# Second attention of a two-layer block: value products per head pair, feature-major, with denominators from summed probabilities

**Profile.** How to read it: one execution, slowest core, us unless ns; L and a number is a source line. 1 busy time by engine, 2 the same in 40 slices (tenths; PEclk the granted TensorE clock), 3 DMA queues, 4 the chain that set the end, 5 groups by cost and what they waited for, 6 DMA issues and landing times.

```text
span 144.4 us, 2424 instructions; the slowest of 8 cores (142.4 to 144.4 us)
## 1 busy us (share of the span) xinstructions
PE 120.9 (84%) x846; PEld 90.0 (62%) x846; DVE 89.0 (62%) x290; ACT 71.4 (49%) x147; POOL 64.3 (45%) x89
## 2 busy tenths in 40 slices
PE   6968699668885977959569899999998868899993
PEld 2434445556653956845456688989996355688663
DVE  1579959774689598976998329021304659566651
ACT  3021223645441244756696779977775058833210
POOL 8624505689949326563729204885110306800000
PEclk9999879999999999999999999999999999999999
DMA  5899799700000000000000000000000000000001
GB/s 141 189 334 325 245 338 267 276 0 0 2 0 1 5 0 0 2 2 5 0 0 0 0 0 5 0 0 0 5 0 0 0 0 5 0 2 2 0 0 36
DMA packets 2236, 7.89 MB, mean 55 GB/s; under 512 B 560, under 2 KB 1248, under 8 KB 1840
## 3 DMA queue, kind: packets, MB, share of 16 engines
q1 hardware_dynamic: 1888, 7.64, 16.9%
q10 hardware_dynamic: 336, 0.10, 0.3%
HBM read 7.61 MB, written 0.13 MB: 54 GB/s over the span
## 4 chain that ended last, share of the span: by engine, by line
PE 43%; DVE 30%; ACT 7%; issue 7%; POOL 5%; DMA 5%; SPq 1%; DVEq 0%; POOLq 0%
PE PS L653 9%; DMA s_RW<-rows 5%; PE PS L522 4%; DVE s_X L1292 4%; PE PS L757 4%; DVE s_stat L1183 3%; DVE s_nrm L1198 3%; PE PS L455 3%; PE PS L457 3%; PE PS L456 2%; PE PS L707 2%; PE PS L708 2%; POOL s_rstd L1008 2%; DVE s_mv L1190 2%; PE PS L673 1%
## 5 line engine op out<-in xcount | busy, mean ns | idle before, releaser
L1008 POOL TENSOR_TENSOR s_rstd<-s_ve,s_mhalf 128x2 f32<-128x2 f32 x14 | 10.0, 712 | 21.2 <-DVE s_ve L1193 20.9
L907 ACT ACTIVATE s_pr<-PS,s_shift,s_rnk 128x256 f32<-128x256 f32 x32 | 16.2, 562 | 4.0 <-PE PS L708 3.9
L468 PE MATMUL PS<-s_idle_src 128*128 128x512 f16 x55 | 15.9, 435 | 1.2 <-DVE s_idle_src L1073 1.2
L653 PEld LDWEIGHTS PS<-s_vt,s_pr 128*128 128x128 f32 x128 | 15.8, 191 | 1.0 <-issue 0.2
L653 PE MATMUL PS<-s_vt,s_pr 128*128 128x65 f32 x128 | 16.4, 271 | 0.0
L1023 POOL TENSOR_TENSOR s_nnk<-s_ssk,s_mhalf 128x8 f32<-128x8 f32 x4 | 6.9, 1724 | 11.8 <-DVE s_ssk L1320 11.7
L843 ACT ACTIVATE s_er<-PS,s_slab 128x256 f32<-128x256 f32 x16 | 7.4, 470 | 7.9 <-PE PS L457 7.9
L468 PEld LDWEIGHTS PS<-s_idle_src 128*128 128x128 f16 x55 | 5.7, 108 | 8.1 <-issue 3.4
L930 ACT ACTIVATE s_er<-PS 128x256 f32<-128x256 f32 x17 | 6.5, 384 | 7.6 <-PE PS L457 6.6
L1002 POOL TENSOR_TENSOR s_gbuf<-s_gbuf 128x512 f16<-128x512 f32 (+1 forms) x9 | 9.9, 1105 | 0.7
L455 PE MATMUL PS<-s_xh,s_gbuf 128*128 128x256 f16 x34 | 9.3, 274 | 0.6 <-ACT s_er L930 0.4
(11 more groups left out here) (251 smaller groups left out, 315.2 us busy)
## 6 DMA issues: line engine op xcount, KB each, us to landing
s_gbuf<-slab SPq DMA_DIRECT2D x1, 2176.0 KB, 18.7
s_slab<-slab SPq DMA_DIRECT2D x1, 1360.0 KB, 21.6
s_slab<-slab SPq DMA_DIRECT2D x1, 1024.0 KB, 13.1
s_slab<-slab SPq DMA_DIRECT2D x1, 768.0 KB, 8.8
s_RW<-rows SPq DMA_DIRECT2D x1, 532.0 KB, 7.4
s_slab<-slab SPq DMA_DIRECT2D x1, 516.0 KB, 10.3
s_slab<-slab SPq DMA_DIRECT2D x1, 404.0 KB, 4.4
s_X<-x SPq DMA_DIRECT2D x2, 128.0 KB, 3.8
```

Of the source, the lines that this page charges most:

```text
L468: mm(to, idle_src[:, 0:P], idle_src[:, :], start=True, stop=True)
L653: last = mm(PV[g][t][:, h % HG * DV:(h % HG + 1) * DV], both(pr[:, n % SLOTS, :], j)[:, tile(t)], vt[:, 2 * kp + j, h, :], start=False, st ...
L907: last = nc.scalar.activation(both(pr[:, k % SLOTS, :], j), both(SIM[SIM_BANK[k]], j), ACT.Exp, bias=shift[:, :], scale=rnk[:, hf, t, hd:h ...
L1008: g.tensor_tensor(rstd[:, s, :], ve[:, s, :], mhalf[:, 0:NT], ALU.pow).then_inc(rstd_ready[s], 1)
```

**Old kernel.**

- time, median of 3 runs: 147.35 us (147.31 to 148.22)
- the profiled execution's own time: 146.48 us
- its span (slowest core): 144.4 us
- busy in the span: TensorE (PE): 120.9 us, 84%
- busy: VectorE (DVE): 89.0 us, 62%
- busy: ScalarE (ACT): 71.4 us, 49%
- busy: GpSimd (POOL): 64.3 us, 45%

**Reference program.**

```python
# per sample: x is (M=32 rows of ctx), latents is (512, 128); 8 heads of 64
x = layer_norm(x, ln_x_w, ln_x_b); latents = layer_norm(latents, ln_l_w, ln_l_b)
q = latents @ Wq
k, v = split(concatenate([x, latents], axis=1) @ Wkv)
q, k, v = map(to_heads, (q, k, v))
q = l2norm(q) * q_scale; k = l2norm(k) * k_scale
sim = einsum('bhid,bhjd->bhij', q, k) * 8.0          # masked on the 32 ctx columns
attn = softmax(sim, axis=-1)
out = einsum('bhij,bhjd->bhid', attn, v)
return layer_norm(out.reshape(b, m, 512) @ Wo, ln_o_w, ln_o_b)
```

**Modification.** The values become the stationary operand (128 keys x 64 features of a head) and the probabilities the moving one (256 queries). The two heads of a pair write the two halves of the partitions of one PSUM tile, so the result is feature-major, as the product with `Wo` wants it: `arow`, the turning and its copies are gone. The column of ones is gone too: VectorE adds up the probabilities of each head pair in SBUF, and TensorE multiplies the sums by a matrix of ones, which gives each denominator on all 64 partitions of its head. VectorE takes the reciprocal of a 128 x 256 tile per pair and multiplies. The last pair's denominators are made from its probabilities directly.

```diff
+            def values_context(pairs):
+                pe.wait_ge(exp_done, 1)
+                for p in pairs:
+                    for i in range(2):
+                        g = (2 * p + i) // HG
+                        if p == 0:
+                            mm(rows_of_head(OT_BANKS[0], i), idle_src[:, 0:D1], idle_src[:, :], start=True, stop=False)
+                        mm(rows_of_head(own_half(p), i), vc[:, 2 * p + i, :], pc[:, g * SH:(g + 1) * SH],
+                           start=(p > 1), stop=False)
+
+            def values(q):
+                kp, p = divmod(q, PAIRS)
+                pe.wait_ge(exp_done, 2 * q + 3)
                 for j in range(2):
-                        last = mm(PV[g][t][:, h % HG * DV:(h % HG + 1) * DV], both(pr[:, n % SLOTS, :], j)[:, tile(t)],
-                                  vt[:, 2 * kp + j, h, :], start=False, stop=(n == GROUP_END[g] and j == 1))
+                    for i in range(2):
+                        last = mm(rows_of_head(own_half(p), i), vt[:, 2 * kp + j, 2 * p + i, :], probs(q, i, j),
+                                  start=False, stop=(p > 0 and kp == 1 and j == 1))
                 last.then_inc(pv_done, 1)

-            def turn_group(g):
...
+            def denominators(p):
+                if p > 0 and p < PAIRS - 1:
+                    pe.wait_ge(rden_ready, p)
+                for i in range(2):
+                    g, own = divmod(2 * p + i, HG)
+                    mm(rows_of_head(den_of(p), i), own_rows[:, own, :], pc[:, g * SH:(g + 1) * SH], start=True, stop=False)
+                pe.wait_ge(dsum_done, PAIRS + p + 1 if p < PAIRS - 1 else PAIRS)
+                for i in range(2):
+                    last = mm(rows_of_head(den_of(p), i), ones64[:, :], dsum(p)[:, i * SH:(i + 1) * SH], start=False,
+                              stop=(p < PAIRS - 1))
+                if p < PAIRS - 1:
+                    last.then_inc(den_psum, 1)
+
+            def last_pair():
+                q, p = 2 * PAIRS - 1, PAIRS - 1
+                for i, j, ready, value in ((0, 0, exp_done, 2 * q + 2), (0, 1, exp_done, 2 * q + 2),
+                                           (1, 0, half_done, 1), (1, 1, exp_done, 2 * q + 3)):
+                    pe.wait_ge(ready, value)
+                    den = mm(rows_of_head(den_of(p), i), ones64[:, :], probs(q, i, j), start=False, stop=(j == 1))
+                    if i + j == 2:
+                        den.then_inc(den_psum, 1)
+                    last = mm(rows_of_head(own_half(p), i), vt[:, KT - 2 + j, 2 * p + i, :], probs(q, i, j), start=False,
+                              stop=(j == 1))
+                last.then_inc(pv_done, 1)
...
# TensorE, late steps
-                    if k >= LAG:
-                        values(k - LAG)
...
-                    if k - LAG - 1 in GROUP_END:
-                        turn_group(GROUP_END.index(k - LAG - 1))
-                elif name == "wo_first":
+                    if k in (2, 3):
+                        values_context((0, 1) if k == 2 else (2, 3))
+                    if k >= 4 and k % 2 == 0 and k < len(ITEMS) + 1:
+                        values(k // 2 - 2)
+                    if k in (15, 16, 17):
+                        denominators(k - 15)
+                elif name == "wo":
+                    denominators(PAIRS - 1)
                     pe.wait_ge(slab_in[IN_D], 16)
-                    output_product(0)
-                elif name == "wo":
-                    turn_group(1)
-                    output_product(1)
+                    pe.wait_ge(aT_ready, 2)
+                    pe.wait_ge(exp_done, len(ITEMS) - 1)
+                    for t in range(NT):
+                        output_product(t, (0, 1))
+                    last_pair()
+                    pe.wait_ge(aT_ready, PAIRS - 1)
+                    for t in range(NT):
+                        output_product(t, (2,))
+                    for t in range(NT):
+                        pe.wait_ge(aT_ready, PAIRS + t)
+                        output_product(t, (PAIRS - 1,)).then_inc(prod_psum[LATE], 1)
...
# ScalarE, exponential of an item
-                            if k > SLOTS:
-                                act.wait_ge(pv_done, k - SLOTS)
+                            q, i = divmod(k - 1, 2)
+                            if i == 0 and q >= PSLOTS:
+                                act.wait_ge(pv_done, q - PSLOTS + 1)
+                                act.wait_ge(dsum_done, q - PSLOTS + 1)
...
# VectorE
+            def finish(p):
+                dve.wait_ge(den_psum, p + 1)
+                v.reciprocal(rden(p), den_of(p)).then_inc(rden_ready, 1)
+                dve.wait_ge(rden_ready, p + 1)
+                dve.wait_ge(pv_done, max(p, 1) + PAIRS + 1)
+                if p < PAIRS - 1:
+                    v.tensor_tensor(aT[:, p, :], own_half(p), rden(p), ALU.mult).then_inc(aT_ready, 1)
+                    return
+                for t in range(NT):
+                    v.tensor_tensor(aT[:, p, tile(t)], own_half(p)[:, tile(t)], rden(p)[:, tile(t)], ALU.mult)\
+                        .then_inc(aT_ready, 1)
+
             def late(step):
                 name, k = named(step)
-                if name == "attn" and k - LAG in GROUP_END:
...
-                        then(v.reciprocal(den[:, g, t, :], heads_of[t][:, :, D1]))
-                        v.tensor_tensor(heads(arow[:, t, g * HG * D1:(g + 1) * HG * D1]), heads_of[t][:, :, 0:D1],
-                                        den[:, g, t, :].unsqueeze(2).broadcast_to([P, HG, D1]), ALU.mult)\
-                            .then_inc(arow_ready, 1)
+                if name == "attn" and k >= 5 and k % 2 == 1 and k < len(ITEMS) + 1:
+                    q = k // 2 - 2
+                    kp, p = divmod(q, PAIRS)
+                    dve.wait_ge(exp_done, 2 * q + 3)
+                    sums = dsum(p).rearrange("p (i s) -> p i s", i=2)
+                    prs = pr[:, q % PSLOTS, :, :].rearrange("p i (j s) -> p i j s", j=2)
+                    if kp == 0:
+                        v.tensor_tensor(sums, prs[:, :, 0, :], prs[:, :, 1, :], ALU.add).then_inc(dsum_done, 1)
+                    else:
+                        then(v.tensor_tensor(sums, sums, prs[:, :, 0, :], ALU.add))
+                        v.tensor_tensor(sums, sums, prs[:, :, 1, :], ALU.add).then_inc(dsum_done, 1)
+                if name == "attn" and k in (16, 17):
+                    finish(k - 16)
                 elif name == "wo":
+                    finish(PAIRS - 2)
+                    finish(PAIRS - 1)
```

More of the change, by code:

```diff
@@ L88 @@
 LAG = 2
[L89 to L92, removed]
+PSLOTS = 2
 SIM_BANK = [n % 2 if n < FIRST_ITEMS else n % 3 for n in range(len(ITEMS))]
@@ L127 @@
     late.attn/15 late.attn/16 late.attn/17
-    late.wo_first late.attn/18 late.wo set.spin/8 late.no_norm late.z_norm late.z_turn
+    late.attn/18 late.wo set.spin/8 late.no_norm late.z_norm late.z_turn
     late.route late.pick/0 late.gate_up/0 late.pick/1 late.gate_up/1 late.gate_up/2 late.gate_up/3 late.pick/2
@@ L217, in two_layer_kernel @@
         qT, qB = sb("qT", [P, H1, SH], F16), sb("qB", [P, H1, SH], F16)
-        vt = sb("vt", [P, KT, H1, DV])
-        pr = sb("pr", [P, SLOTS, 2 * SH])
+        vt = sb("vt", [P, KT, H1, D1])
+        pr = sb("pr", [P, PSLOTS, 2, 2 * SH])
         pc = sb("pc", [P, GROUPS * SH])
-        den = sb("den", [P, GROUPS, NT, HG])
-        arow = sb("arow", [P, NT, INNER])
         aT = sb("aT", [P, PAIRS, SH])
@@ L297, in two_layer_kernel @@
         sqc, kcf = (aT[:, k * PAIRS // 2:(k + 1) * PAIRS // 2, :].rearrange("p a s -> p (a s)") for k in range(2))
-        kc16 = arow[:, 0, :].bitcast(F16).rearrange("p (h d) -> p h d", h=H1)
+        kc16 = pr[:, 0, 0, :].bitcast(F16).rearrange("p (h d) -> p h d", h=H1)
         kc = sb("kc", [P, H1, P], F16)
@@ L310, in two_layer_kernel @@
         yT = qf[:, 0, 0:SH]
-        vc = sb("vc", [P, H1, DV])
+        vc = sb("vc", [P, H1, D1])
+        ones64, own_rows = sb("ones64", [P, D1]), sb("own_rows", [P, HG, D1])
         qks = sb("qks", [P, D1])
@@ L326, in two_layer_kernel @@
         SIM = [bank(0, SA), bank(0, SB_), bank(1, SA)]
-        PV = [[bank(g, RS), bank(g, TR)] for g in range(GROUPS)]
-        OUT_TURN, LAST_TURN = bank(1, SB_), [bank(1, SB_), bank(1, SA)]
-        WO_PS = [bank(0, RS), bank(0, TR)]
+        OT_BANKS = [bank(0, RS), bank(0, TR), bank(1, RS)]
+        WO_PS = [bank(1, SB_), bank(0, SA)]
         GATE_PS, UP_PS = [bank(0, SA), bank(0, SB_)], [bank(0, RS), bank(1, TR)]
@@ L337, in one, with own_half, den_of, dsum @@
             return src[:, 0:SH]
-        def out_turn(g, t, q):
-            return LAST_TURN[t][:, q * P:(q + 1) * P] if g == GROUPS - 1 else both(OUT_TURN, q)[:, t * P:(t + 1) * P]
+        def own_half(p):
+            return OT_BANKS[max(p - 1, 0)][:, p % 2 * SH * (p < 2):][:, 0:SH]
+        def den_of(p):
```

(62 more changed lines are left out.)

**Forecast.** TensorE was taken to bound the attention. Exponentials would end 3.3 us earlier, but added reciprocals alternating with TensorE would put Wo at about 115.3, 3.7 us later: 151.0 us, range 147.0 to 157.0.

**After the run.** Slower: a run takes 5.0% more time than it did.

| | before | after |
|---|---|---|
| time, median | 147.33 us (147.22 to 148.22, 4 runs) | 155.19 us (154.46 to 157.99, 4 runs) |
| ratio | | 1.050, 95% interval 1.042 to 1.058 |
| profiled execution: its own time, span | 146.48, 144.4 us | 154.96, 153.2 us |
| spans of the eight cores | 142.4 to 144.4 us | 149.8 to 153.2 us |
| mean granted clock of TensorE, by core | 0.988 to 1.000 | 0.944 to 0.977 |

The kernel became 5% slower. The page of the changed kernel, its slowest core: the shares of the engines and the granted clock in 40 slices.

What follows compares the result with a forecast made beforehand.

Steps and rivals of the forecast that it cites:

- the wide reciprocal: VectorE, near the attention's end: four reciprocals of 128 x 256 added, each about 1.76 us, 2.2 us with its multiplication.
- The way to faster that the prediction named: VectorE's finishes: a wide reciprocal costs about a multiplication, 0.42 us, saving some 1.3 us each, giving 146 us.
- the column halves overlap: TensorE's value products: a pair's four take about 0.93 us if halves overlap, 1.86 us in a row; chance two in three.
- the chain of reciprocals at full clock: Attention's end: reciprocals alternate with TensorE; first starts near 102, two finishes end near 108, last pair 113, Wo about 115.3.
- seven products of the last pair: TensorE, before the last reciprocal: it waits for seven unoverlapped products, 3.2 us.
- the clock was taken as full: TensorE at the attention's end: the forecast sum has no term for a lower granted clock.
- the start of the chain: Attention: ScalarE sets the pace, 1.07 us an item; last exponential ends about 3.3 us earlier, first reciprocal starts near 102.
- its 3.7 us: Product with Wo: read at about 115.3 instead of 111.56, 3.7 us later than now, giving 151.0 us.

**Why the prediction was right on the direction and short by 4 us.**

The forecast was 151.0 us (147 to 157), slower with 0.75; measured were 155.19 us, 5.0% more than before.

**The main cause.** The new denominators cost far more than the new value products gain, because most of their work stands behind the last exponential, in a chain between VectorE and TensorE. The tail, from the end of the last exponential to VectorE's first read of the product with Wo, was 3.58 us before; without any denominators it is 2.52 us, with them 11.26 at full clock and 12.6 to 14.6 as the kernel stands. The whole stretch, from the start of the context's exponential to that read, adds up as follows; the middle three lines are from cores whose granted clock stayed at 1.00 in it:

```
before                                                            30.91 us
value products in column halves, no denominators   (24.13 + 2.52)  26.65   -4.26
+ sums, products and copies in place of reciprocals               33.23   +6.58
+ reciprocals, TensorE's clock kept at full                       37.23   +4.00
+ the clock as it falls by itself                          38.5 to 41.1   +1.3 to +3.9
```

In time of the slowest core, without the denominators the kernel took 143.45 us, with copies instead of reciprocals 149.7, with the reciprocals and TensorE kept busy by idle products about 153.2 (ratio 1.040), and as it is 155.19.

**Right: the wide reciprocal.** It was put at 1.76 us, on the line through 4 columns (176 ns) and 16 columns (252 ns); it measured 1.756. With a copy (0.42 us) in its place the tail behind the last exponential fell from 12.6 to 14.6 us to 7.25 to 8.15. The way to faster that the prediction named, a reciprocal as cheap as a multiplication (146 us), would not have been one: with copies of that price the kernel still took 149.7 us. The Trainium skill, in "VectorE: DVE Perf Modes", section "First, the fixed hardware budget", says that the reciprocal is an iterative divide with a repeat count of 8; the trace fits that, with 1756 ns against 424 for a copy of the same tile.

**Right: the column halves overlap.** The forecast gave that two chances in three. The two halves are the two heads of a pair, on 64 columns of the array each. A pair's four products of 256 columns took 1.01 us, where four in a row would take 1.86 at the price of the old 260-column product (0.465 us). The Trainium skill, in "TensorE: Matmul & The Clock Gate", section "Part 3: Packing small matmuls — row/col tiling", says that matmuls at different tile positions of the array run concurrently; the trace agrees, with 1.01 us against 1.86.

**Right: the chain of reciprocals at full clock.** From the start of the first reciprocal to the product with Wo the forecast had 13.3 us, in pieces of 6 (two finishes, that is reciprocal and multiplication, with a sum between them), 5 (denominators, first products with Wo, the last pair) and 2.3 us. With TensorE kept busy by idle products it measured 13.39, in pieces of 5.7, 5.1 and 2.7. The tail was forecast at 11.1 us and measured 11.26 there. The mechanism was the right one, but that the second piece fits so well is luck: in it, seven products of the last pair were put at 3.2 us and took 2.4, while the denominators and the first products with Wo were left 1.8 us and took 2.7.

**Wrong: the clock was taken as full.** This is one of two steps that failed, and the larger one on the slowest core, with 3.9 us. The sum had no term for it. Reciprocals that TensorE has to wait for leave it idle: it stood still for 2.4 us ahead of the third pair's denominators, and the granted clock was 0.50 (1.2 GHz) from 109 to 115 us on the slowest core. The four records of denominator products there took 1.12 us instead of 0.58, and the eight records of the product with Wo 2.01 instead of 1.09. On six of the eight cores the clock was back after some 3.4 us, and their tail was 12.6 to 13.3 us instead of 14.6. With idle products in the gaps the stretch was 37.23 us on every core instead of 38.5 to 41.1.

**Wrong: the start of the chain.** This is the other step, 2.0 us at full clock. The forecast let ScalarE set the pace, with the last exponential 3.3 us earlier and the first reciprocal at 102, that is 21.8 us into the stretch. Measured at full clock, the last exponential came 1.4 us earlier and the first reciprocal 23.84 us into the stretch, 2.0 us later than forecast; where the clock fell in the middle of the attention it was 0.9 us and 24.9. Without denominators ScalarE does set the pace, and the gain is 27.33 - 24.13 = 3.2 us on the cores at full clock. With them, ScalarE and the first reciprocal wait for VectorE's sums of probabilities, which stand in VectorE's order behind pieces of the expert weights that wait for GpSimd (ScalarE waits 0.97 and 0.88 us on one core). With two of those pieces moved behind the sums the exponentials ended 1.09 us earlier, but the first reciprocal began only 0.52 us earlier, waiting for TensorE's products then, and the stretch was 0.27 us shorter, as one moved piece now stood between two reciprocals.

**The sum.** The forecast's stretch is 115.3 - 80.16 = 35.1 us, from the start of the context's exponential in the kernel before to the forecast product with Wo. The late start adds 2.0 and the chain 0.1, which makes the 37.23 at full clock; the fallen clock adds 1.3 to 3.9. The forecast counted its 3.7 us from 111.56, the read of the second query tile; from the first read, at 111.07, they are 4.2, against 10.1 measured on the slowest core.

**What stays open.** The 6.58 us for sums, products and copies is one number: 1.84 of it lies ahead of the end of the last exponential and 4.74 behind, but no run parts it among the three. Of the 2.0 us by which the chain began late, the moved pieces gave back 0.52; which of the products ahead of it hold the rest, no run shows. The interval of the run with the moved weight pieces (ratio 1.044 to 1.064) is too wide to show its 0.27 us in the time.

**What to carry to other kernels.**

Ask first where a softmax's denominators end up: a reciprocal costs by columns, so widening it from 4 columns per query tile to 256 per head pair turned a 0.18 us step into a 1.76 us one, on the path that sets the end. A gain ahead of a serial chain between two engines is worth little if the chain, and not the work ahead of it, sets the end: exponentials that ended 1.09 us earlier gave 0.27. And price TensorE's waits twice: for the time, and for what the products behind the wait cost if the clock falls (here about twice, 1.12 us instead of 0.58).

**What the runs showed that I had not expected.**

Going back from column halves to full-width products costs something: a full-width similarity product right behind a group of halves takes 0.22 us in the chain, the next 0.11, and in the kernel before the first one behind the value products took 0.11 as well. The Trainium skill, in "TensorEngine Tiling (Array Packing)", section "Key Properties", says that a change of the tiling mode drains the engine; the trace agrees with about 0.1 us, though no run separates this cause from others.

The same wait does not bring the same clock on every core: ahead of the first similarities of the other half's keys TensorE idled 2.0 us on all cores, and between 92 and 98 us the granted clock was 0.72 to 0.73 on cores 0 and 4, 0.83 on core 5 and 1.00 on cores 1, 2, 3, 6 and 7.

GpSimd's passes over the weight pieces became slower beside VectorE's new sums: the mean of the nine scalings rose from 615 to 737 ns. Of the four in the attention, the one with no sum beside it kept its 0.62 us, and the three beside sums rose from 0.62 to 0.99 us (two of 512 columns) and from 0.41 to 0.78 (256 columns).
